# Row sums, normalisation and linear attention of a two-layer network in one loop over chunks, and weight loads moved beside the slot picking

## The chip, the core and the metric

The program runs on one core of a Trainium2 chip. Its engines work side by side and wait for one another through semaphores: TensorE (PE; PEld is its loading of the stationary operand), VectorE (DVE), ScalarE (ACT), GpSimd (POOL) and SyncE (SP), which here only issues transfers. Each engine works off its own instructions in the order written. The metric is the device time of the whole program in microseconds (us), the median of several executions.

## The reference

Four layers follow one another on 4 x 1024 tokens of width 128: a Gaussian-biased attention, a mixture of 64 experts with 6 per token, a linear attention with its feed-forward part, and a mixture of 8 experts with 2 per token. Around each layer stands `x = x + layer(layernorm(x))`. The change lies between the second layer's end and the third layer's attention:

```python
y = jnp.zeros_like(xf).at[tok].add(contrib * wf[:, None])      # six expert rows per token, summed
...
x = x + _L0_ffn_ref(_layernorm(x, axis=-1), ...)
x = x + _L1_attn_ref(_layernorm(x, axis=-1), ...)
...
def linear_attn(q, k, v):                                      # inside _L1_attn_ref
    q = jax.nn.softmax(q * scale, axis=-1)
    k = jax.nn.softmax(k * scale, axis=-2)
    context = jnp.einsum('bhnd,bhne->bhde', k, v)
    return jnp.einsum('bhnd,bhde->bhne', q, context)
h = layer_norm(x, ln1_g, ln1_b)                                # x is normalised already: a second time
...
x = x + attn @ wo + bo
h = layer_norm(x, ln2_g, ln2_b)
x = x + jax.nn.gelu(h @ w_ff1 + b_ff1) @ w_ff2 + b_ff2
```

## The kernel before

The 4096 tokens are 32 tiles of 128 rows; a chunk is four tiles (`CH`), so there are eight chunks (`NC`), and a batch of 1024 tokens is two of them. `X` holds the residual, `XO` its normalised copy. The program is a row of blocks; each ends when all engines have reached its end. The blocks that matter here:

- `pick_slots`: VectorE alone finds, by eight rounds of MAX8 and MATCH_REPLACE8 over 128 x 2048 keys (L1160, L1161), the tokens of each of the 64 experts. TensorE turns the list at the end. SyncE and GpSimd have nothing in this block.
- `routed_experts`: GpSimd gathers token rows, TensorE multiplies, GpSimd scatters weighted rows to a buffer in memory (`pick_rows`), six per token.
- `combine`: SyncE loads the six rows of each token chunk by chunk (`yk`, 1.5 MB each, four buffers), then the third layer's weights (`w8`) and the fourth layer's expert weights (`w7`). VectorE sums the six (`reduce_sum`, L1485), adds them to X (L1493), and takes statistics (L1479). When all eight chunks are done it finishes the statistics of all 32 tiles at once, GpSimd raises the variances to the power -1/2 (L1397), VectorE writes XO (L744) and takes the statistics of XO, and GpSimd takes their power.
- `linear_attention`: GpSimd first splits the `w7` weights into two parts (`do_split`, L1422 and L1426), then adds a bias to XO (L1594). VectorE normalises XO to `h` (L744), TensorE turns it (L1607), ScalarE copies it with scale and bias (L1695), TensorE makes k (L1614) and q, v (L1618). VectorE takes the maxima of q and subtracts them (L1767, L1773), ScalarE takes the exponential, VectorE sums and divides (L1782 to L1787), TensorE turns q (L1628). For each batch of two chunks VectorE takes the maximum of k (L1794), ScalarE the exponential, TensorE turns it (L1638) and forms the context (L1645), VectorE masks it (L1802), TensorE applies it (L1654) and projects (L1661), VectorE adds the result to XO and takes statistics (L1810, L1814). The order is written by hand in one `body` per engine, and a batch's later steps stand one batch behind. At the end one power of 32 values per row (L1397) closes the block.
- `feed_and_experts`: feed-forward part and the fourth layer. SyncE begins it with the loads `w10`; its first VectorE instruction is L2325.

`Steps` counts an engine's own instructions, so that a dependent one waits for the one before.

## Time and profile before

| What | us |
|---|---|
| median of 3 runs (1731.84 to 1739.59) | 1733.74 |
| the profiled execution | 1732.53 |
| its span, first to last instruction | 1730.7 |
| pick_slots, about | 1010 to 1058 |
| routed_experts, to the first row sum | 1058 to 1202 |
| row sums and normalisation (`combine`), from the first sum | 1202 to 1288 |
| linear attention | 1288 to 1413 |
| feed-forward part and fourth layer | 1413 to 1731 |

Over the whole span PE is busy 74%, DVE 68%, ACT 45% and POOL 22%. These are averages over stages with different limits, so each stage is read by itself. Times in the rows count from the span's start.

### The profile page before, as it was taken

What the parts mean: (1) busy time and instruction counts of PE and PEld (TensorE: products, weight loads), DVE (VectorE), ACT (ScalarE), POOL (GpSimd) and SP (SyncE); (2) the same over time, 40 slices, a digit from 0 to 9 for tenths busy, and PEclk for the clock granted to TensorE, in tenths of its full rate; (3) what the DMA queues carried; (4) which work ended last, traced back from release to release, by engine and by line L of the source; (5) the groups of instructions that cost most, each with busy time, mean ns of one, the idle gap of its engine ahead of it and who ended that gap; (6) DMA issues with size and microseconds to landing.
All of it is one profiled execution on the core that took longest, in us unless ns stands there. A gap on an engine that the chain in (4) does not pass through costs nothing. (4 is left out here: it accounts for less than half of the span.)

```text
span 1730.7 us, 29767 instructions
## 1 busy us (share of the span) xinstructions
PE 1279.8 (74%) x9389; PEld 733.4 (42%) x9389; DVE 1180.5 (68%) x2840; ACT 774.7 (45%) x1044; POOL 384.0 (22%) x530
## 2 busy tenths in 40 slices
PE   4779999999998999999985821651007749928993
PEld 2344444444443434444343511541005537727883
DVE  3568899899988878999516885322966545554555
ACT  1111777777777767777872300000003324304441
POOL 0221111111111001110022101551042032773552
PEclk9865999999999979999998855555558869958997
DMA  2001110011111111111100103543600000112224
GB/s 63 0 0 47 48 40 32 33 41 48 49 49 49 48 48 49 48 48 48 48 12 25 49 23 79 127 99 141 233 15 1 0 6 5 46 49 61 69 71 159
DMA packets 64214, 91.24 MB, mean 53 GB/s; under 512 B 11058, under 2 KB 43164, under 8 KB 64075
## 3 DMA queue, kind: packets, MB, share of 16 engines
q1 hardware_dynamic: 57195, 76.43, 12.8%
q0 software_dynamic: 6880, 13.02, 3.2%
q8 instruction: 79, 1.29, 0.3%
q14 instruction: 60, 0.49, 0.1%
HBM read 42.00 MB, written 49.05 MB: 53 GB/s over the span
## 5 line engine op out<-in xcount | busy, mean ns | idle before, releaser
L711 DVE TENSOR_REDUCE mx<-psum 128x1 f32<-128x512 f32 x1024 | 630.5, 682 | 78.8 <-PE psum L559 77.8
L666 ACT ACTIVATE probs<-psum 128x1024 f32<-128x1024 f32 x512 | 519.2, 1026 | 165.8 <-PE psum L583 159.2
L559 PE MATMUL psum<-akT,aqT 32*128 32x512 f32 x1024 | 396.2, 530 | 12.4 <-DVE mx L711 7.7
L599 PE MATMUL psum<-probs,vaug 128*32 128x256 f32 x4096 | 331.3, 402 | 0.1
L583 PE MATMUL psum<-aqT,akT 32*128 32x512 f32 x1024 | 262.2, 507 | 8.7 <-DMA aqT<-mT 4.8
L559 PEld LDWEIGHTS psum<-akT,aqT 32*128 32x128 f32 x1024 | 177.0, 193 | 74.9 <-DVE mx L711 54.8
L583 PEld LDWEIGHTS psum<-aqT,akT 32*128 32x128 f32 x1024 | 97.5, 187 | 217.2 <-issue 160.6
L301 POOL TENSOR_TENSOR scaled<-qkv,qscale 128x256 f32<-128x256 f32 x16 | 9.8, 615 | 580.2 <-ACT akT L651 580.2
L599 PEld LDWEIGHTS psum<-probs,vaug 128*32 128x32 f32 x4096 | 85.5, 110 | 124.8 <-issue 73.3
L1607 PE MATMUL psum<-ident,h 128*128 128x128 f32 x32 | 5.3, 292 | 124.3 <-DVE h L744 124.3
L2032 POOL DMA_INDIRECT pair_rows<-yo,dest x71 | 69.4, 977 | 78.7 <-DVE dest L2484 74.1
L1296 ACT ACTIVATE silu<-psum 88x512 f32<-88x512 f32 x8 | 4.7, 593 | 168.6 <-PE psum L1323 168.6
L2023 POOL DMA_INDIRECT slot_rows<-slotrows,slot x64 | 62.6, 978 | 28.7 <-issue 16.9
L2492 DVE TENSOR_TENSOR hid<-sil,psum 128x256 f32<-128x256 f32 x71 | 29.9, 421 | 53.6 <-ACT sil L2304 52.1
L1695 ACT ACTIVATE h1T<-psum,l_ln 128x512 f32<-128x512 f32 x8 | 6.2, 772 | 132.4 <-PE psum L1607 132.3
L1485 DVE TENSOR_REDUCE ysumt<-yk 128x128 f32<-128x768 f32 x32 | 43.9, 1433 | 24.2 <-DMA yk<-pick_rows 24.2
L1607 PEld LDWEIGHTS psum<-ident,h 128*128 128x128 f32 x32 | 4.2, 150 | 126.2 <-issue 125.7
L2304 ACT ACTIVATE sil<-psum 128x256 f32<-128x256 f32 x71 | 27.3, 384 | 54.9 <-PE psum L2202 54.9
L2221 PE MATMUL psum<-down,hidT 128*128 x284 | 46.8, 287 | 0.0
L1397 POOL TENSOR_TENSOR mv_all<-mv_all,neg_half 128x32 f32<-128x32 f32 x3 | 16.3, 5446 | 136.1 <-DVE mv_all L758 136.1
L795 POOL TENSOR_TENSOR X<-X,bo 128x512 f32 x8 | 9.9, 1267 | 146.5 <-DMA bo<-in_bo 146.5
L1275 POOL DMA_INDIRECT pick_rows<-yo,didx x32 | 31.7, 991 | 35.9 <-DVE yo L1371 24.9
(322 smaller groups left out, 2112.8 us busy)
## 6 DMA issues: line engine op xcount, KB each, us to landing
slot_rows<-pads SPq DMA_DIRECT2D x32, 585.0 KB, 4.2
pick_rows<-zeros SPq DMA_DIRECT2D x48, 256.0 KB, 2.1
yk<-pick_rows SPq DMA_DIRECT2D x8, 1536.0 KB, 9.1
xg<-slot_rows SPq DMA_DIRECT2D x71, 65.0 KB, 1.8
token_rows<-xrow SPq DMA_DIRECT2D x8, 512.0 KB, 2.8
XO<-pair_rows SPq DMA_DIRECT2D x8, 512.0 KB, 4.4
w1b<-in_w1T SPq DMA_DIRECT2D x8, 352.0 KB, 4.4
w3b<-in_w3T SPq DMA_DIRECT2D x8, 352.0 KB, 5.1
```

The lines of the kernel that those rows point to most:

```text
L559: last = e.matmul(bank[:], qT[u % NG][r, i * P:(i + 1) * P], kT[u % NG][r, c * 512:(c + 1) * 512], start=True, stop=True)
L583: last = e.matmul(scores[:, n % 2, j, :], kT[g][r, kt * P:(kt + 1) * P], qT[g][r, hf * QH:(hf + 1) * QH], start=True, stop=True)
L599: last = e.matmul(ctxp[h * R:(h + 1) * R, q], vaug[g][:, kt, h, :], probs[:, (2 * k + h // 2) % SLOTS, h % 2, q], start=(kt == 0 and part ...
L666: a.activation(probs[:, n % SLOTS, :, :], scores[:, n % 2, :, :], ACT.Exp)\
L711: dve.reduce_max(mx[:, h, i, c:c + 1], bank[:], X_AXIS).then_inc(tp_free, 1)
L1275: pool.indirect_dma_start(out=t["ybuf"], out_offset=bass.IndirectOffsetOnAxis(ap=didx[i][:, k:k + 1], axis=0), in_=yo[i][:, k, :], in_offs ...
L1485: last = dve.reduce_sum(ysum[:, i % 2, k, :], yk[:, i, k, :].rearrange("p (s d) -> p d s", s=K0), X_AXIS)
L2023: pool.indirect_dma_start(out=t["slots"], out_offset=bass.IndirectOffsetOnAxis(ap=slot[:, c * CH + k, a:a + 1], axis=0), in_=rows[:, c % R ...
L2032: pool.indirect_dma_start(out=t["ypair"], out_offset=bass.IndirectOffsetOnAxis(ap=dest[:, n % (2 * YB):n % (2 * YB) + 1], axis=0), in_=yo[ ...
L2221: last = e.matmul(bank, hidT[:, n % 2, i * P:(i + 1) * P], w_down[:, bass.ds(expert[n] * F1 + i * D, D)], start=False, stop=(i == 1))
L2304: a.activation(sil[:, n % 2, :], ps[2 + n % 2][:, 0:F1], ACT.Silu).then_inc(sl, 1)
L2492: dve.tensor_tensor(hid[:, n % 2, :], sil[:, n % 2, :], ps[2 + n % 2][:, F1:2 * F1], ALU.mult)\
```

## The change

`combine` and `linear_attention` become one function, `combine_and_attend`, with one loop over chunks, written out without hardware loops. In turn i VectorE normalises chunk i-1, works on q of chunk i-2 and sums the rows of chunk i; the steps of a batch stand between. Statistics are finished chunk by chunk. XO's own statistics are not measured: its mean is zero and its variance follows from that of X, by a reciprocal and one more instruction (`ms[:, 2]`); GpSimd's power takes both variances of a chunk (8 values per row), and ScalarE, not VectorE, scales XO to `h`. The bias is added per chunk, and the last statistics are finished per batch. All transposes of h and q share one bank, `ps[4]`. The loads `w7` to `w10` and the split go to `pick_slots`, whose SyncE and GpSimd were empty; the buffers are allocated earlier for that.

```diff
@@ pick_slots
+        @block.sync
+        def _(sp):
+            t["w7"]["load"](sp)
+            for w in ("w8", "w9", "w10"):
+                load_weights(sp, t[w])
+        @block.gpsimd
+        def _(pool):
+            t["w7"]["do_split"](pool)
...
-def combine(nc, t, sem, ps):
...
-def linear_attention(nc, t, sem, ps):
+def combine_and_attend(nc, t, sem, ps):
...
         @block.gpsimd
         def _(pool):
-            t["w7"]["do_split"](pool)
...
+            for i in range(NC + 4):
+                if there(i - 1):
+                    c = i - 1
+                    pool.wait_ge(h_r, c + 1)
+                    xc = XO[:, tiles(c), :]
+                    pool.tensor_tensor(xc, xc, bo[:].unsqueeze(1).broadcast_to([P, CH, D]), ALU.add)\
+                        .then_inc(biased, 1)
+                if there(i):
+                    pool.wait_ge(own, (i + 1) * DEV_STEPS)
+                    v = ms[:, 1:3, tiles(i)]
+                    pool.tensor_tensor(v, v, t["neg_half"][:, 0:2 * CH].rearrange("p (a k) -> p a k", a=2),
+                                       ALU.pow).then_inc(rst, 1)
...
         @block.tensor
...
+            for i in range(NC + 3):
+                if there(i - 3):
+                    turn_q(i - 3)
+                if there(i - 1):
+                    turn(i - 1)
+                if ended(i - 2) is not None:
+                    turn_k(ended(i - 2))
+                if ended(i - 3) is not None:
+                    apply(ended(i - 3))
+                if there(i - 1):
+                    project(i - 1)
+                if ended(i - 2) is not None:
+                    context(ended(i - 2))
+                if ended(i - 3) is not None:
+                    output(ended(i - 3))
...
         @block.scalar
...
+            for i in range(NC + 3):
+                if there(i - 3):
+                    copy_q(i - 3)
+                if there(i - 1):
+                    normalise_again(i - 1)
+                if ended(i - 2) is not None:
+                    exp_k(ended(i - 2))
+                if there(i - 1):
+                    copy_h(i - 1)
+                if there(i - 2):
+                    values_and_exp_q(i - 2)
+                if ended(i - 2) is not None:
+                    copy_exp_k(ended(i - 2))
+                if ended(i - 3) is not None:
+                    copy_applied(ended(i - 3))
+                if there(i - 1):
+                    copy_k(i - 1)
...
         @block.vector
...
+            def add_rows(c):
+                dve.wait_ge(ld[c % YB], 16 * (c // YB + 1))
+                for k in range(CH):
+                    last = dve.reduce_sum(ysum[:, k, :], yk[:, c % YB, k, :].rearrange("p (s d) -> p d s", s=K0),
+                                          X_AXIS)
...
+                s.do(dve.reciprocal(vrec[:], ms[:, 1, tiles(c)]))
+                s.done(dve.tensor_scalar(ms[:, 2, tiles(c)], vrec[:], -EPS, 1.0 + EPS, ALU.mult, ALU.add))
...
+            for i in range(NC + 4):
+                if there(i - 1):
+                    normalise(i - 1)
+                if ended(i - 3) is not None:
+                    context(ended(i - 3))
+                if ended(i - 2) is not None:
+                    maxima_k(ended(i - 2))
+                if there(i - 2):
+                    less_maxima(i - 2)
+                if ended(i - 4) is not None:
+                    add(ended(i - 4))
+                if there(i):
+                    add_rows(i)
+                if there(i - 2):
+                    softmax_q(i - 2)
+                if ended(i - 4) is not None:
+                    statistics(ended(i - 4))
...
@@ feed_and_experts
         def _(sp):
-            load_weights(sp, t["w10"])
```

`there(c)` says that chunk c exists; `ended(c)` is the batch that chunk c ends, or nothing.

VectorE at the row sums, in the program before: sums (L1485), the add to X and statistics, without any of the attention's work between them.

```order
L1485 TENSOR_REDUCE ysumt<-yk 128x128 x4
L1479 BN_STATS stats<-X 128x6 x4
L1493 TENSOR_TENSOR X<-X,ysumt 128x512
L1485 TENSOR_REDUCE ysumt<-yk 128x128 x4
L1479 BN_STATS stats<-X 128x6 x4
L1493 TENSOR_TENSOR X<-X,ysumt 128x512
```

VectorE after the sums and statistics of chunk 3, in the changed program; `qd`, `qn` and `qs` belong to q, `cmat` is the masked context of the first batch.

```order
L1733 TENSOR_REDUCE qd<-qe 128x16
L1734 RECIPROCAL qd<-qd 128x16
L1737 TENSOR_TENSOR qn<-qe,qd 128x512
L1709 TENSOR_SCALAR XO<-X,mean_dev 128x128 x4
L1749 RECIPROCAL krec<-ksum 128x1
L1750 SCALAR_TENSOR_TENSOR cmat<-psum,krec,l_block 128x128
L1718 TENSOR_REDUCE qm<-psum 128x8 x2
L1724 TENSOR_TENSOR qs<-psum,qm 128x128 x4
L1688 TENSOR_REDUCE ysumt<-yk 128x128 x4
L1693 TENSOR_TENSOR X<-X,ysumt 128x512
```

Between two groups of four sums there stand now the softmax of one chunk, the normalisation of the next, and a batch's step.

GpSimd around the split in the program before: it stands behind the two powers of `combine`, at the head of `linear_attention` and ahead of the bias.

```order
L1397 TENSOR_TENSOR mv_all<-mv_all,neg_half 128x32 x2
L1436 UNCONDITIONAL_BRANCH
L1586 UNCONDITIONAL_BRANCH
L1422 CAST gateup7high<-gateup 128x2048 x2
L1426 TENSOR_TENSOR gateup7low<-gateup,gateup7high 128x2048 x2
L1590 UNCONDITIONAL_BRANCH
L1590 ISA
L1594 ISA
L1594 TENSOR_TENSOR XO<-XO,l_bo 128x1024
```

GpSimd around the split in the changed program: behind the last key rows of the gate, ahead of the first gather.

```order
L948 TENSOR_TENSOR keyrow<-mask,tokv 128x256
L886 UNCONDITIONAL_BRANCH
L1158 UNCONDITIONAL_BRANCH
L1427 CAST gateup7high<-gateup 128x2048 x2
L1431 TENSOR_TENSOR gateup7low<-gateup,gateup7high 128x2048 x2
L1136 UNCONDITIONAL_BRANCH
L1254 UNCONDITIONAL_BRANCH
L1265 COPY sidx<-gidx 128x4
L1269 DMA xg<-token_rows,sidx 128x256 x4
```

The split has moved ahead of all of `routed_experts`, into the block in which VectorE picks.

## Rows read from the trace of the kernel before

**Rows 1.** Stages: us; busy us of PE, PEld, DVE, ACT, POOL; PEclk; DMA.
```profile
1058.00:1202.00 144.00, 63.69 (x416) 56.50 (x416) 33.28 (x121) 4.74 (x8) 65.85 (x80) 0.50 0.43 108
...
1301.00:1386.00 85.00, 61.56 (x276) 46.21 (x276) 48.71 (x144) 33.32 (x60) 9.41 (x4) 0.82 0.00 0
```
**Rows 2.** Timeline, 1202 to 1301: start, us, engine, line, what, count, idle before.
```profile
1201.97 5.50 DVE L1485 TENSOR_REDUCE ysumt<-yk 128x128 f32<-128x768 f32 x4 [24.20 <-DMA yk<-pick_rows]
...
1257.77 5.47 POOL L1397 TENSOR_TENSOR mv_all<-mv_all,neg_half 128x32 f32<-128x32 f32 x1 [69.99 <-DVE mv_all L758]
...
1288.25 3.73 POOL L1422 CAST gateup7high<-gateup 128x2048 fp32r<-128x2048 f32 x2 [0.48 <-POOLq L1436]
1288.28 12.80 DVE L744 TENSOR_SCALAR h<-XO,mv_all 128x128 f32<-128x128 f32 x4 [6.02 <-PEq L1436]
...
1292.06 8.95 POOL L1426 TENSOR_TENSOR gateup7low<-gateup,gateup7high 128x2048 fp32r<-128x2048 f32 x2
```
**Rows 3.** Timeline, linear attention, VectorE's steps for one chunk and one batch.
```profile
1308.21 0.76 DVE L1767 TENSOR_REDUCE qm<-psum 128x8 f32<-128x256 f32 x2 [6.10 <-PE psum L1618]
...
1309.00 0.88 DVE L1773 TENSOR_TENSOR qs<-psum,qm 128x128 f32<-128x128 f32 x4
...
1312.55 0.69 DVE L1782 TENSOR_REDUCE qd<-qe 128x16 f32<-128x512 f32 x1 [1.64 <-ACT qe L1710]
...
1313.55 0.69 DVE L1787 TENSOR_TENSOR qn<-qe,qd 128x512 f32<-128x512 f32 x1
...
1339.05 1.28 DVE L1810 TENSOR_TENSOR XO<-XO,psum 128x512 f32 x2
...
1384.21 1.64 DVE L1814 BATCH_NORM_STATS2 stats<-XO 128x6 f32<-128x128 f32 x8
```
**Rows 4.** Timeline, the end of linear attention and the next block's first instruction.
```profile
1303.25 2.07 PE L1614 MATMUL psum<-h1T,l_wk 128*128 128x512 f32 x2 [0.93 <-ACT h1T L1695]
...
1385.78 1.20 DVE L1794 TENSOR_REDUCE km<-k1T 128x1 f32<-128x1024 f32 x1
...
1396.06 3.74 PE L1654 MATMUL psum<-q1T,cmat 128*128 128x512 f32 x4 [0.64 <-DVE cmat L1802]
...
1403.00 1.28 DVE L1810 TENSOR_TENSOR XO<-XO,psum 128x512 f32<-128x512 f32 x2 [6.99 <-PE psum L1661]
...
1407.16 5.44 POOL L1397 TENSOR_TENSOR mv_all<-mv_all,neg_half 128x32 f32<-128x32 f32 x1 [47.05 <-DVE mv_all L758]
...
1413.43 0.25 DVE L2325 COPY bf2rep<-ff_bf 128x128 f32<-128x128 f32 x1 [6.34 <-PEq L1539]
```
**Rows 5.** Timeline, feed-forward part: one chunk's add, statistics' last step, power, next normalisation.
```profile
1436.70 0.69 DVE L2340 TENSOR_TENSOR X<-X,psum 128x512 f32<-128x512 f32 x1 [4.04 <-PE psum L2145]
...
1439.15 0.16 DVE L758 TENSOR_TENSOR mv_all<-tmp 128x4 f32<-128x4 f32 x1
...
1439.42 1.11 DVE L2332 TENSOR_SCALAR h<-XO,mv_all 128x128 f32<-128x128 f32 x4
...
1439.40 1.02 POOL L2016 TENSOR_TENSOR mv_all<-mv_all,neg_half 128x4 f32<-128x4 f32 x1 [7.08 <-DVE mv_all L758]
```
**Rows 6.** Timeline, slot picking: the first round of VectorE.
```profile
1012.63 2.29 DVE L1160 MAX8 firstk<-fold 128x8 f32<-128x2048 f32 x1
...
1015.04 2.28 DVE L1161 MATCH_REPLACE8 work<-firstk,fold 128x2048 f32<-128x2048 f32 x1
```
**Rows 7.** Timeline of SyncE, the last weight issue; transfers, KB and us to landing.
```profile
1233.85 3.01 SPq L1412 DMA_DIRECT2D down<-in_down_w  x1
...
down<-in_down_w SPq DMA_DIRECT2D x1, 0.5 KB, 11.0
```
**Rows 8.** Timeline, the bias on GpSimd and VectorE's instructions beside it.
```profile
1317.05 2.35 POOL L1594 TENSOR_TENSOR XO<-XO,l_bo 128x1024 f32 x1 [12.39 <-DVE h L744]
1317.07 0.69 DVE L1782 TENSOR_REDUCE qd<-qe 128x16 f32<-128x512 f32 x1 [0.22 <-ACT qe L1710]
...
1318.08 1.87 DVE L1787 TENSOR_TENSOR qn<-qe,qd 128x512 f32<-128x512 f32 x1
```

More of the change, by code:

```diff
@@ L1580, in _ @@
+        ended = lambda c: c // CB if 0 <= c < NC and c % CB == CB - 1 else None
+        there = lambda c: 0 <= c < NC
         @block.sync
         def _(sp):
-            for counter in (k_copied, v_copied, q_copied, added):
-                sp.sem_inc(counter, START)
-            load_weights(sp, t["w9"])
+            for c in range(NC):
+                if c >= YB:
+                    sp.wait_ge(summed, c - YB + 1)
+                sp.dma_start(yk[:, c % YB, :, :], y[c]).then_inc(ld[c % YB], 16)
@@ L1754, in _ @@
         @block.vector
         def _(dve):
-            dve.wait_ge(ld, LOADED)
-            def normalise(c, i):
-                normalise_chunk(dve, h[:, i, :, :], XO, mv, c).then_inc(nrm, 1)
+            dve.wait_ge(ld8, LOADED)
+            def add_rows(c):
+                dve.wait_ge(ld[c % YB], 16 * (c // YB + 1))
+                for k in range(CH):
+                    last = dve.reduce_sum(ysum[:, k, :], yk[:, c % YB, k, :].rearrange("p (s d) -> p d s", s=K0),
+                                          X_AXIS)
+                last.then_inc(summed, 1)
+                dve.wait_ge(summed, c + 1)
+                xc = X[:, tiles(c), :]
+                dve.tensor_tensor(xc, xc, ysum[:], ALU.add).then_inc(xs, 1)
+                dve.wait_ge(xs, c + 1)
+                for k in range(CH):
+                    dve.bn_stats(stats[:, c * CH + k, :], X[:, c * CH + k, :]).then_inc(stat, 1)
+                dve.wait_ge(stat, (c + 1) * CH)
+                s = Steps(dve, own, c * DEV_STEPS, alone=True)
+                finish_stats(dve, s, stats[:, tiles(c), :], ms[:, 0:2, tiles(c)], tmp, CH)
+                s.do(dve.reciprocal(vrec[:], ms[:, 1, tiles(c)]))
+                s.done(dve.tensor_scalar(ms[:, 2, tiles(c)], vrec[:], -EPS, 1.0 + EPS, ALU.mult, ALU.add))
+                assert s.n == DEV_STEPS, s.n
@@ L1761, in less_maxima, with normalise @@
+            def normalise(c):
+                dve.wait_ge(rst, c + 1)
+                for k in range(CH):
+                    tile = c * CH + k
+                    last = dve.tensor_scalar(XO[:, tile, :], X[:, tile, :], ms[:, 0, tile:tile + 1],
+                                             ms[:, 1, tile:tile + 1], ALU.subtract, ALU.mult)
+                last.then_inc(xo_r, 1)
             def less_maxima(c):
@@ L1783, in softmax_q @@
                 s.do(dve.reciprocal(qd[:], qd[:]))
-                if not first:
+                if c:
                     dve.wait_ge(q_turned, c)
@@ L1813, in add @@
                 for k in range(TB):
-                    dve.bn_stats(stats[:, b * TB + k, :], XO[:, b * TB + k, :]).then_inc(stat, 1)
-            def body(b, first, last):
-                if not first:
-                    maxima_k(b - 1)
-                less_maxima(b * CB)
-                if not last:
-                    dve.wait_ge(turned, b * CB + 1)
-                    normalise(b * CB + 2, 0)
-                softmax_q(b * CB, first)
-                if not first:
-                    context(b - 1)
-                less_maxima(b * CB + 1)
-                if not last:
-                    dve.wait_ge(turned, b * CB + 2)
-                    normalise(b * CB + 3, 1)
-                softmax_q(b * CB + 1)
-                if not first:
-                    add(b - 1)
@@ L2582, in network @@
             output_projection(nc, t, sem, ps)
+        t["XO"] = sb("XO", [P, NT, D])
+        t["w7"] = expert_weights(nc, t, sb, sem)
+        t["w8"], t["w9"], t["w10"] = (weights(t, sb, sem) for weights in (
+            linear_weights, feed_forward_weights, router_weights))
         with ExitStack() as c:
+            t["w7"]["raw"] = sb("gateup7", [P, E1, 2, F1], F32, c)
             for n, dt in (("slotv", F32), ("tok", F32), ("full", F32), ("gidx", I32)):
@@ L2590, in network @@
             routed_experts(nc, t, sem, ps)
-        t["XO"] = sb("XO", [P, NT, D])
-        t["w7"] = expert_weights(nc, t, sb, sem)
-        t["w8"], t["w9"], t["w10"] = (weights(t, sb, sem) for weights in (
-            linear_weights, feed_forward_weights, router_weights))
-        combine(nc, t, sem, ps)
-        linear_attention(nc, t, sem, ps)
+        combine_and_attend(nc, t, sem, ps)
         feed_and_experts(nc, t, sem, ps)
```

257 lines of the change are left out of this document (76 added, 181 removed).

## The prediction

> **What bounds the kernel now.** I read the page's busy shares first, then a table of busy time by stage, then the timeline of the two stages that the change joins. From the first row sum, at 1201.97, to the first VectorE instruction of the next block, at 1413.43 [rows 2, 4], pass 211.5 us; nothing before or behind this stretch is rewritten, so the gain has to come from it, or from the picking, into which other work is put. The stretch falls into three parts with different limits.
>
> First the row sums: VectorE sums without a pause and TensorE has nothing to do. One chunk's four sums take 5.5 us [rows 2].
>
> Then work in single file. At 1257.77 GpSimd begins a power over 32 values per row that takes 5.47 us, and VectorE has no other work for it. Up to 1288.28 follow the writing of XO, XO's statistics and a second such power. Then four normalisations of VectorE take 12.80 us, because GpSimd's split of the weights (3.73 and 8.95 us) runs at the same time [rows 2]; the same four take 1.11 us elsewhere [rows 5]. The chain thus stands for about 43 us between the end of the sums and 1301.
>
> Then the attention. From 1301 to 1386 TensorE is busy 61.56 of 85 us, VectorE 48.71 and ScalarE 33.32 [rows 1]. No engine is full: VectorE waits for TensorE (6.10 us ahead of the maxima) and for ScalarE (1.64 us ahead of the softmax) [rows 3]. These are waits within one chunk, which other work can fill, and the row sums are such work.
>
> **The change part by part.** The new loop is bound by VectorE if the others keep up, so I add up VectorE's turns.
>
> One chunk's sums, add and statistics: 5.5 us [rows 2]; from the add's start at 1436.70 to the end of the statistics' last step at 1439.31, 2.6 us in a stage that does the same for a chunk [rows 5]; and the two new dependent steps, put at 0.45 from the 0.16 of such a step and about as much again for its hand-over [rows 5]. That is 8.6. Normalising to XO: 1.1 [rows 5]. Maxima of q and their subtraction, 1308.21 to 1309.88: 1.7. Softmax of q, 1312.55 to 1314.24: 1.7 [rows 3]. For a batch: maximum of k 1.4 (1.20 and a small step) [rows 4]; masking the context, two small operations, put at 0.5; adding to XO 1.28; eight statistics 1.64 with some 1.1 for the steps behind them (2.6 less the add's 0.69 and half of 1.64), so 2.7 [rows 3, 5]. Gone from VectorE are the statistics of XO and the second normalisation, which ScalarE now does; added is nothing but the two small steps.
>
> The power now covers 8 values per row. It took 1.02 us for 4 [rows 5] and 5.44 for 32 [rows 4]; by that slope 8 take 1.65, with the hand-over 1.8. In turns 1 and 2 nothing stands between the statistics and the normalisation that waits for this, so VectorE loses 1.8 each time. From turn 3 on the softmax of 1.7 stands there and 0.1 is left.
>
> The turns, in us: turn 0, 8.6. Turn 1, 1.8 + 1.1 + 8.6 = 11.5. Turn 2, 1.8 + 1.1 + 1.7 + 8.6 + 1.7 = 14.9. Turn 3, with the maximum of k, 14.6. Turn 4, with the masking, 13.7. Turn 5, with maximum, add and statistics, 18.5. Turn 6, 13.6. Turn 7, 18.4. Together 113.8.
>
> Do the others keep up? VectorE needs q of chunk c one turn after it has normalised c. Between lie ScalarE's scaling (four pieces as large as VectorE's 1.11, put at 1.1), four transposes (put at 1.1), ScalarE's copy (0.8), in every second turn the product with the context (3.74 at the lower clock, 1.2 GHz [rows 4]), k (2.07 [rows 4]) and q and v, twice as much, 4.1: about 13 us after the normalisation, and it is wanted 13.7 + 1.1 + 1.4 less 1.1 = 15 us after it. So it fits, by some 2 us, even at the lower clock. The sums cover it; without them it would cost 9 to 13 us a chunk.
>
> The bias on GpSimd is 2.35 us for a batch [rows 8], so about 1.2 for a chunk. It starts when ScalarE has scaled, while VectorE is at maxima or sums. Neither is slowed: a reduction beside the bias took its 0.69, whereas the division of q, which reads two tiles, took 1.87 instead of 0.69 [rows 3, 8]. The power doesn't hold VectorE up either: four normalisations beside it took 1.11 [rows 5]. I count nothing for both; if each bias blocked for its whole length, it would be 8 x 1.2 = 10 us.
>
> **The end** isn't covered by sums any more. After turn 7: normalisation 1.1, scaling 1.1, transposes 1.1, the second-last batch's product 3.74, k 2.07, its copy 0.6 and hand-overs 0.3, so the last maximum of k starts at 10. In the kernel before it takes from 1385.78 to 1403.00, 17.2 us, from there to the add of the last batch [rows 4]. Here the exponential of k stands on ScalarE behind the copy of q of chunk 6, which waits for TensorE behind q and v (4.1) and a projection (put at 2): 5.1 later than the maximum allows, and 0.7 more for turning the last q. Then add, statistics and power, 5.8, and 0.8 for the change of block (1412.60 to 1413.43 [rows 4]). That is 39.6. At the higher clock the products would take half: 32.
>
> Sum: 113.8 + 39.6 = 153.4 in place of 211.5, a gain of 58. I give back 1.5 for hand-overs between engines (about 0.1 in each of twelve turns) that the rows don't show one by one: 56.5.
>
> **The loads and the split** leave the path. Before, they cost the 11.7 us by which the first normalisations were late, which are in the 211.5 already. In the picking SyncE's queue was empty: it issues 27 transfers, the slowest 3.01 us, and the last piece of `w7` landed 11.0 us after its issue [rows 7]. So all is there some 15 us into a block of 48 us, and the split's 12.7 ends 20 us before the picking does. Queued behind them are only the next block's first weights and gathers, which wait for the block's end anyway. If the cover were gone, 12.7 us would stand at the end of the block. Dropping `w10` from the head of the next block I cost at nothing: four normalisations and a memory clearing stand there whatever SyncE does.
>
> **The rivals.** *The split slows the picking.* Half of the picking is MATCH_REPLACE8, 2.28 us each, which is shown with two operands [rows 6], and the division of q above waited for a GpSimd operation that reads [rows 8]. If it counts as reading two tiles, VectorE loses up to the split's 12.7 us, about 10 in the mean: 1687. Against it: the first operand is eight values per row, and 2.28 us for 2048 is what MAX8 takes with one operand [rows 6]. No row shows it beside such work.
> The Trainium skill, "SBUF — State Buffer", section "Who interferes with whom", says that a VectorE instruction with two inputs in SBUF and a GpSimd one that reads SBUF exclude each other for the whole length of the first; by that rule the trace's division agrees, and the question is only whether eight values count as an input.
>
> *TensorE becomes the bound.* With 63.69 of 144 us busy it was granted 0.50, which is 1.2 GHz, throughout the routed experts; with 61.56 of 85 it was granted 0.82 [rows 1]. The new loop spreads the same work over more time, so the lower clock is likely. At that level two turns hold some 29 us of TensorE's work (transposes 4.4, k 4.1, q and v 8.2, exponential of k about 2, context 3.8, product 3.74, projection 2 to 4) against VectorE's 32. If waits within TensorE's order add 8 us to that, three to four pairs of turns are 5 us longer each: 1697. For it: the margin of 2 us above. Against it: every wait of TensorE's is for something begun a turn before.
>
> *Engines in step, slower.* The two transposes share one bank, so turn i's transposes wait for q's copy, which waits for the softmax that ends VectorE's turn before. If TensorE then comes a whole turn late with q, VectorE waits in each turn for scaling, transposes, copy, k, q and v and the exponential (1.1 + 1.1 + 0.8 + 2.07 + 4.1 + 1.3 = 10.4): 8 x 10.4 = 83 us more, 1760. It decides where that chain is longer than VectorE's turn; by my sum it is shorter by 2.
>
> *The overlap doesn't come about.* Then only the single file goes: 43 us, less eight statistics by chunk (about 1.5 each more than at once) and the later end: about 1700. It is the far side of the second rival.
>
> **How the numbers follow.** The profiled execution took 1732.53, 1.2 under the median of 1733.74. 1732.53 - 56.5 + 1.2 = 1677. I give the forecast 0.75, the slowed picking 0.10, TensorE as the bound or a lost overlap 0.11, engines in step 0.02, and 0.02 to a result near no change for reasons not seen. The range: below, the end at the higher clock (7 less) and few hand-overs lost, and a bias or power that costs less, 1664; above, TensorE as the bound, 1698. A measurement of this kernel can tell about 0.5%, 8.7 us, from no change; so faster 0.94, same 0.03, slower 0.03.
>
> **What would show it.** Right: from the first sum to the next block's first VectorE instruction about 155 us; VectorE idle below a tenth from the third turn to the eighth; no wait of sums for transfers; MATCH_REPLACE8 still 2.28 us beside the split; 35 to 40 us from the end of the last sums' turn to the next block. Wrong: q's maxima waiting for TensorE in most turns (second or third rival), MATCH_REPLACE8 of 4 us and more (first), normalisations stretched beside the bias or the power, or a granted clock so low in the next block that its 318 us grow.

## The result and the profile after

The changed kernel takes 1666.34 us (median of 10 runs, 1660.62 to 1671.17) against 1733.76 for the kernel before; the ratio is 0.960, with a 95% interval of 0.9571 to 0.9629. That is 67.4 us less; the forecast was 56.5 less, 1677 in a range from 1664 to 1698. The profiled execution took 1676.04 us, with a span of 1674.2.

From the first row sum, at 1212.21, to the next block's first VectorE instruction, at 1357.38, pass 145.2 us where 211.5 passed before [rows 2, 4]: 66.3 less. This stretch is the yardstick of all that follows. The whole time isn't as good a one: in the 14 profiles of this study the slot picking began between 1005.88 and 1030.68 us, although the code ahead of it is the same in all of them. That start follows the granted clock of the first 1000 us, of which TensorE is busy 893 to 899 in every trace: 0.92 where it is earliest, 0.91 in the eight traces from 1007.83 to 1015.85, 0.90 in the four from 1018.38 to 1020.98, and 0.88 where it is latest.

The two parts of the stretch, the turns and the end, in the table by stage of the changed kernel (us; busy us of PE, PEld, DVE, ACT, POOL; granted clock; DMA):

```profile
1212.21:1325.92 113.71, 59.40 (x234) 42.02 (x234) 103.99 (x270) 37.73 (x78) 23.74 (x16) 0.70 0.26 94
1325.92:1357.38 31.46, 17.58 (x86) 12.24 (x86) 17.08 (x62) 10.18 (x19) 6.22 (x5) 0.83 0.00 0
```

In the turns VectorE is busy 103.99 of 113.71 us; in the attention of the kernel before it was 48.71 of 85 [rows 1]. In the last six of the eight turns it is 86.41 of 93.00, so VectorE is idle for 7%, and no sums behind the first wait for a transfer. VectorE's waits of more than 0.2 us from the first sums on (us in total, times, the longest):

```profile
DVE XO L1758 <- PE psum L1595: 5.2, 1, 5.2
DVE qd L1733 <- ACT qe L1643: 4.3, 2, 2.4
DVE XO L1709 <- POOL mean_dev L1521: 4.3, 6, 1.9
DVE bf2rep L2268 <- PEq L1455: 2.2, 1, 2.2
DVE km L1743 <- ACT k1T L1634: 2.0, 1, 2.0
```

Only the third line lies in the turns: the powers, 1.88 and 1.76 us in turns 1 and 2 and next to nothing after. The maxima of q, which waited 6.10 us for TensorE before [rows 3], wait for nothing. The other lines belong to the end, of which these are the steps that count (timeline; start, us):

```profile
1325.95 1.11 DVE L1709 TENSOR_SCALAR XO<-X,mean_dev 128x128 f32<-128x128 f32 x4
...
1329.34 3.62 PE L1588 MATMUL psum<-q1T,cmat 128*128 128x512 f32 x4
...
1332.75 1.72 PE L1547 MATMUL psum<-h1T,l_wk 128*128 128x512 f32 x2
...
1334.31 1.89 PE L1551 MATMUL psum<-l_wqv,h1T 128*128 128x256 f32 x8
...
1335.14 1.22 DVE L1743 TENSOR_REDUCE km<-k1T 128x1 f32<-128x1024 f32 x1 [1.98 <-ACT k1T L1634]
...
1338.95 1.14 ACT L1651 ACTIVATE k1e<-k1T,km 128x1024 f32<-128x1024 f32 x1
...
1342.50 2.05 PE L1580 MATMUL psum<-vtok,ktok 128*128 128x128 f32 x16 [1.11 <-ACT ktok L1656]
...
1346.09 1.98 PE L1588 MATMUL psum<-q1T,cmat 128*128 128x512 f32 x4 [1.10 <-DVE cmat L1750]
...
1351.28 1.28 DVE L1758 TENSOR_TENSOR XO<-XO,psum 128x512 f32<-128x512 f32 x2 [5.24 <-PE psum L1595]
...
1357.38 0.24 DVE L2268 COPY bf2rep<-ff_bf 128x128 f32<-128x128 f32 x1 [2.22 <-PEq L1455]
```

The same product with the context takes 3.62 us at 1329 and 1.98 at 1346; in the kernel before it took 3.74 at this place [rows 4]. The end begins at the lower clock, 1.2 GHz, and goes on at the higher, 2.4 GHz.

The slot picking, with the split beside it. First the timeline, with one load of eight values on VectorE and the split on GpSimd, then VectorE's groups by shape (instructions, busy us, mean ns, idle before):

```profile
1024.33 0.09 DVE L1172 MATCH_VALUE_LOAD work<-firstk,fold 128x8 f32 x1
...
1030.94 3.73 POOL L1427 CAST gateup7high<-gateup 128x2048 fp32r<-128x2048 f32 x2 [18.68 <-DMA down<-in_down_w]
...
1034.75 9.00 POOL L1431 TENSOR_TENSOR gateup7low<-gateup,gateup7high 128x2048 fp32r<-128x2048 f32 x2
```
```profile
L1171 DVE MAX8 firstk<-work 128x8 f32<-128x2048 f32 x4 | 9.2, 2295 | 0.1
L1172 DVE MATCH_REPLACE8 work<-firstk,fold 128x2048 f32<-128x2048 f32 x4 | 9.1, 2275 | 0.0
```

MATCH_REPLACE8 still takes 2.28 us [rows 6]. The picking lasts 47.77 us, from 1019.49 to 1067.26, as before, and the split is over at 1043.75. The trace also shows what the first rival of the prediction left open: the eight values per row are taken in by an instruction of their own ahead of each MATCH_REPLACE8 (MATCH_VALUE_LOAD, 128x8, 0.09 us), and the row of MATCH_REPLACE8 has 128x2048 alone as its input.

### The profile page after: what moved, and what is told of

It is laid out like the page before. It is cut to its first block and busy times, and to the rows that moved or that the text cites. A ratio compares the mean times of both kernels' runs of the same rounds, so it can differ in the third digit from the quotient of the medians.

```text
span 1674.2 us, 29548 instructions
## 1 busy us (share of the span) xinstructions
PE 1293.4 (77%) x9389; PEld 735.6 (44%) x9389; DVE 1161.7 (69%) x2855; ACT 785.9 (47%) x1076; POOL 388.5 (23%) x543
## 5 line engine op out<-in xcount | busy, mean ns | idle before, releaser
L559 PE MATMUL psum<-akT,aqT 32*128 32x512 f32 x1024 | 399.0, 536 | 12.9 <-DVE mx L711 8.3
L559 PEld LDWEIGHTS psum<-akT,aqT 32*128 32x128 f32 x1024 | 177.5, 195 | 75.9 <-DVE mx L711 56.5
L1540 PE MATMUL psum<-ident,h 128*128 128x128 f32 x32 | 8.9, 433 | 58.0 <-ACT h L1623 58.0
L1286 POOL DMA_INDIRECT pick_rows<-yo,didx x32 | 31.7, 991 | 37.5 <-DVE yo L1382 26.6
L1334 PE MATMUL psum<-xgT,w1b 128*88 128x64 f32 x128 | 20.8, 357 | 22.2 <-DVE xgT L1377 22.2
L2164 PEld LDWEIGHTS psum<-down,hidT 128*128 128x128 f32 x284 | 37.4, 192 | 0.0
L1388 DVE TENSOR_TENSOR hid<-silu,psum 88x512 f32<-88x512 f32 x8 | 5.5, 684 | 45.7 <-ACT silu L1307 45.7
```

The lines of the kernel that those rows point to most:

```text
L559: last = e.matmul(bank[:], qT[u % NG][r, i * P:(i + 1) * P], kT[u % NG][r, c * 512:(c + 1) * 512], start=True, stop=True)
L1286: pool.indirect_dma_start(out=t["ybuf"], out_offset=bass.IndirectOffsetOnAxis(ap=didx[i][:, k:k + 1], axis=0), in_=yo[i][:, k, :], in_offs ...
L2164: last = e.matmul(bank, hidT[:, n % 2, i * P:(i + 1) * P], w_down[:, bass.ds(expert[n] * F1 + i * D, D)], start=False, stop=(i == 1))
```

## The experiments

"The stretch" always means first row sum to the next block's first VectorE instruction, in the trace: 211.5 us before, 145.2 in the changed kernel. Ratios are to the kernel before. The edits are shown shortened. "The end" is the part of the stretch behind VectorE's last instruction of turn 7.

**One part alone.** The kernel before, with only the loads and the split moved:

```diff
 (pick_slots)
+        @block.sync
+            t["w7"]["load"](sp)
+            for w in ("w8", "w9", "w10"): load_weights(sp, t[w])
+        @block.gpsimd
+            t["w7"]["do_split"](pool)
 (combine, linear_attention, next block)
-            load_weights(sp, t["w8"])
-            t["w7"]["load"](sp)
-            load_weights(sp, t["w9"])
-            t["w7"]["do_split"](pool)
-            load_weights(sp, t["w10"])
```

> One part of the change alone: the kernel before, with the loads of later weights and the split beside the picking, and everything else as it was. My theory: in the kernel before the first four normalisations of the attention took 12.80 us because of the split and 1.11 us elsewhere, so the 211.5 us from the first row sum to the next block become about 200 (11.7 less), the picking stays as long, and the time is about 0.7% below the kernel before; the other 54 us of the change come from the pipeline. Rival: the normalisations were only the first thing late, and something else (the weights, the first transposes) then takes their place: under 4 us gained.

The stretch is 199.4 us, 12.1 less than before; the picking lasts 47.78. The time is 1728.65 us, ratio 0.9962 (0.9923 to 1.0001): by itself a gain that the time doesn't tell from none. One reason stands in the trace: from the picking's start to the first sum it is 194.2 us here and 191.8 in the kernel before. The first normalisations are back to 1.1 us for four, and GpSimd's bias follows in its place:

```profile
1296.08 2.14 DVE L744 TENSOR_SCALAR h<-XO,mv_all 128x128 f32<-128x128 f32 x8 [6.02 <-PEq L1446]
...
1298.43 2.35 POOL L1600 TENSOR_TENSOR XO<-XO,l_bo 128x1024 f32 x1 [2.86 <-DVE h L744]
```

So my theory held for the stretch, and 54.2 us of it are left to the pipeline.

**The overlap undone.** VectorE sums and measures all chunks, GpSimd takes their powers, then the changed kernel's turns follow without sums:

```diff
+            for i in range(NC):
+                add_rows(i)
             for i in range(NC + 4):
...
-                if there(i):
-                    add_rows(i)
```

> The overlap undone, the rest of the change kept: VectorE sums and measures all eight chunks first and GpSimd takes their eight powers, then the attention's turns follow in their order without sums in them. It asks what the cover of the waits is worth. The prediction said that without the sums as cover a chunk costs 9 to 13 us more: the stretch is 145.2 + 72 to 104 = 217 to 249 us. A milder form, in which VectorE's waits reach over two turns and TensorE's own 9 to 14 us a turn set the pace: 8 x 8.8 of sums + 8 turns of 10 to 12 + an end of 31 = 181 to 197. Rival: the gain came from the end of the single file and the split, not from the overlap: within 15 us of 145.2.

The stretch is 165.5 us, 20.4 more than in the changed kernel; the time is 1687.27 us, ratio 0.9698 (0.9621 to 0.9776). The sums take 69.2 us and what follows 96.3. None of the three expectations came: the prediction's 217 to 249, the milder 181 to 197, and the rival's "within 15 us of 145.2". VectorE's waits after the sums, of this kernel and then of the one before it in this list, show why:

```profile
DVE qd L1733 <- ACT qe L1643: 19.7, 8, 3.6
DVE qm L1718 <- PE psum L1551: 8.0, 1, 8.0
DVE XO L1758 <- PE psum L1595: 5.2, 1, 5.2
DVE krec L1749 <- PE psum L1580: 3.0, 1, 3.0
DVE bf2rep L2268 <- PEq L1455: 2.2, 1, 2.2
DVE km L1743 <- ACT k1T L1634: 1.0, 1, 1.0
```
```profile
DVE qd L1788 <- ACT qe L1716: 17.1, 8, 3.9
DVE qm L1773 <- PE psum L1624: 14.0, 4, 5.9
DVE krec L1807 <- PE psum L1651: 11.4, 4, 8.3
DVE XO L1816 <- PE psum L1667: 7.0, 1, 7.0
DVE bf2rep L2330 <- PEq L1547: 6.3, 1, 6.3
```

Without any sums the turns leave VectorE one wait a chunk, 2.5 us in the mean, for the exponential of q; the maxima wait for TensorE once, at the start. The chain from normalisation to q has had a whole turn by then, and TensorE, now denser, works at a granted clock of 0.85 where the turns with sums had 0.70 in the mean:

```profile
1285.00:1350.00 65.00, 48.88 (x234) 36.37 (x234) 37.41 (x124) 36.25 (x77) 11.51 (x10) 0.85 0.00 1
```

With these two runs the gain of 66.3 us falls into parts. From before to the split moved, 12.1. From there to sums first, 33.8. From there to the changed kernel, 20.4. The 33.8 can be read further from the two traces, though no run has it singly. With the split moved alone the sums take 54.6 us, the single file of powers and statistics 31.7 and the attention 113.0; with sums first it is 69.2, 0 and 96.3. So the single file, less what its work costs by chunk, is worth 17.1 us, and the new order of the attention 16.7. The waits above add up to that last number: 6.0 less for the maxima, 8.4 for the context, 1.8 for the projection and 4.1 at the change of block (behind a power over 8 values in place of 32), against 2.6 more for the exponential of q and 1.0 for the maximum of k.

**What sets the turns.** First less work for VectorE: sums over three of the six rows.

```diff
-  dve.reduce_sum(ysum[:, k, :], yk[:, c % YB, k, :].rearrange("p (s d) -> p d s", s=K0), X_AXIS)
+  dve.reduce_sum(ysum[:, k, :], yk[:, c % YB, k, 0:K0 // 2 * D].rearrange("p (s d) -> p d s", s=K0 // 2), X_AXIS)
```

> The sums take three of the six rows of a token, so half of that part of the computation is left out; nothing else changes. It asks whether VectorE's work sets the length of the turns. My theory: a chunk's four sums fall from about 5.85 us to about 3.0, and q is ready some 5 us before VectorE wants it (in the turn at 1262 the products of q and v end at 1272.2, the maxima are wanted at about 1277.7), so all of it is gained: 8 x 2.85 = 23 us, the stretch 122. First rival: TensorE has only the 2 us to spare that the prediction gave it, so 16 us at most, and VectorE then waits for the projections of q in the later turns. Second rival: the transfers of the rows set the pace: about 0.

The stretch is 119.6 us, 25.6 less; the time is 1644.84, ratio 0.9451 (0.9389 to 0.9514). The turns fall from 13.7 and 18.2 us to 10.1 and 14.7, the eight together by 27.6, while the end grows by 2.1 to 33.5 (granted clock 0.77 in place of 0.83). The maxima of q wait in none of the turns. The four sums take 2.09 us instead of 5.50, which is less than half. VectorE's work sets the turns, and TensorE keeps up with turns 3.5 us shorter.

Then more work for TensorE: useless products of k in each turn but the last, four or ten.

```diff
                 e.matmul(ps[1][:], wk[:], hT[:, c % 2, :], start=True, stop=True).then_inc(kmm, 1)
+                if c < NC - 1:
+                    for _ in range(4):
+                        e.matmul(ps[0][:], wk[:], hT[:, c % 2, :], start=True, stop=True)
```

> In each turn but the last TensorE does four more products of k, whose result nobody reads, between k and q. A product of k took 1.02 us at the higher clock and 2.07 at the lower, so this adds 4 us a turn at the higher and 8 at the lower. My theory: TensorE has some 5 us to spare in the turns at the higher clock, so only the first two turns grow, by up to 5 us each, and the granted clock rises earlier, which gives back about 2 us in the end (the product with the context there took 3.62 us and later ones 1.98): the stretch 143 to 155 us. Rival, the 2 us of the prediction: seven turns grow by 2 to 6 us each: 160 to 187.

> The same with ten more products of k in each turn but the last: 10 us more a turn at the higher clock, 20 at the lower. My theory: this is over the spare time of some 5 us, so TensorE sets the pace and each of seven turns grows by about 5 us, the first two by up to 17: the stretch 185 to 215 us, and VectorE waits for the projections of q in every turn. Rival, in which TensorE's place in the chain matters little: under 165 us.

With four the stretch is 145.7 us: every turn is as long as in the changed kernel but the one behind the first products, 0.5 us longer. The rival with 2 us to spare falls; my theory's range held, though it had the first two turns grow by up to 5 us each. The time, though, is 1687.49 us (1668.23 to 1689.99), ratio 0.9694 (0.9624 to 0.9765), 21 above the changed kernel: in the profiled execution 11.2 of the 12.9 us more lie ahead of the picking, in code that is the same, and this is the trace with the lowest granted clock there, 0.88. Why it is the lowest isn't known.

With ten the stretch is 159.4 us, 14.3 more, and the time 1684.58, ratio 0.9702 (0.9658 to 0.9746). My theory had 40 to 70 more. The rival's range, under 165, holds, but not its reason, that TensorE's place in the chain matters little: the maxima wait 5.21 us for TensorE once, then 0.69 twice, and the masking of the context waits 2.2 to 3.9 us. The stage that begins 20 us after the first sum, 3 us into the first of the added products, shows what I had missed:

```profile
1232.89:1258.89 26.00, 22.72 (x76) 12.43 (x75) 17.96 (x47) 9.13 (x21) 5.84 (x4) 1.00 0.30 113
```

The granted clock is 1.00 there, in the changed kernel 0.67 in the stage at the same distance from the first sum. With the added work the clock is higher, and the work that was there gets faster: for chunk 1, k takes 1.12 us here and 2.07 in the changed kernel, the four transposes 0.60 and 1.12.

**The split's cover.** First the split four times over in the picking:

```diff
-            t["w7"]["do_split"](pool)
+            t["w7"]["do_split"](pool, 4)
```

> The split is done four times over beside the picking. One split took 12.73 us and ended at 1043.75, the picking ended at 1067.26. My theory: it costs the picking nothing however long it runs beside it (MATCH_REPLACE8 stays 2.27 us and MAX8 2.29), and the cover ends when the picking does: the fourth split ends at about 1043.75 + 38.2 = 1082, so the next block's first gathers and the program are about 14.5 us later than in the changed kernel. Rival: the split slows the picking a little all along: then the picking itself ends later than 47.8 us after its first instruction.

The time is 1685.99 us, ratio 0.9709 (0.966 to 0.9758). From the start of the picking to the first row sum it is 207.6 us instead of 192.7: 14.9 more, as forecast. MAX8 and MATCH_REPLACE8 keep their 2295 and 2275 ns. The medians lie 19.7 us apart, so some 5 of them lie elsewhere. And the picking itself lasts 53.92 us, 6.15 more, and that I had not forecast. It is in four small steps behind the eight rounds: a copy takes 0.82 us in place of 0.18, and three scalings now stand beside the last subtraction of the third split and the casts of the fourth (GpSimd, then VectorE):

```profile
1056.31 9.00 POOL L1432 TENSOR_TENSOR gateup7low<-gateup,gateup7high 128x2048 fp32r<-128x2048 f32 x2
1065.38 3.72 POOL L1428 CAST gateup7high<-gateup 128x2048 fp32r<-128x2048 f32 x2
1069.18 8.94 POOL L1432 TENSOR_TENSOR gateup7low<-gateup,gateup7high 128x2048 fp32r<-128x2048 f32 x2
```
```profile
L1184 DVE TENSOR_SCALAR tok<-slotv 128x32 f32<-128x32 f32 x1 | 2.3, 2342 | 0.0
...
L1185 DVE TENSOR_SCALAR gidx<-tok 128x32 int32<-128x32 f32 x1 | 1.9, 1914 | 0.0
L1186 DVE TENSOR_SCALAR full<-slotv 128x32 f32<-128x32 f32 x1 | 1.8, 1801 | 0.0
```

Each takes 0.18 us in the changed kernel. The first begins at 1063.01 and ends at 1065.35, with the subtraction; the other two end with one cast each. They cost nothing more here, since the gathers wait for the split's end anyway.

Then the split back in the pipeline's block, with the loads still early:

```diff
 (pick_slots)
-            t["w7"]["do_split"](pool)
 (combine_and_attend, gpsimd)
+            t["w7"]["do_split"](pool)
             pool.wait_ge(ld8, LOADED)
```

> The changed kernel with the split of the weights put back at the head of GpSimd's work in the pipeline's block; the loads stay beside the picking. The question is what the move of the split is worth once the loads are early. My theory by the trace of the changed kernel: GpSimd is idle for 22.54 us ahead of its first power, at 1221.38, and the block begins at about 1205; the split's 12.73 us end at about 1218, 3 us early, so the stretch from the first sum to the next block stays within 2 us of 145.2. Rival: the split there holds up VectorE's first sums (5.50 us a chunk) and the first power, as it held up the normalisations in the kernel before: up to 12.7 us more.

The stretch is 147.6 us, 2.4 more; the time is 1668.32, ratio 0.960 (0.9529 to 0.9672). That is just outside the 2 us of my theory and far from the rival's 12.7. The split is over before the first power; the first sums take 5.62 us instead of 5.50, and the add behind them 1.07 instead of 0.69. So of the move it is the early loads that matter; the split could stand in either place at nearly the same time. Of the 2.4 us, 1.8 lie in the end, whose code is the same. There the clock was granted at 0.76 instead of 0.83, and TensorE's work on the last context took 3.78 us instead of 2.05:

```profile
1336.05 3.78 PE L1577 MATMUL psum<-vtok,ktok 128*128 128x128 f32 x16 [1.11 <-ACT ktok L1653]
```

**The end.** Two steps in another order, nothing left out:

```diff
 (vector)
                     normalise(i - 1)
+                if i < NC + 3 and ended(i - 5) is not None:
+                    statistics(ended(i - 5))
...
-                if ended(i - 4) is not None:
-                    statistics(ended(i - 4))
+            statistics(B - 1)
 (scalar)
+                if i == NC + 1:
+                    exp_k(B - 1)
                 if there(i - 3):
                     copy_q(i - 3)
```

> Two steps of the end put in another order, nothing added or left out. The statistics of a finished batch (2.6 us on VectorE) stand behind the next normalisation instead of ahead of it, and in the last batch ScalarE takes the exponential of k ahead of the copy of q of chunk 6. My theory: the end is a chain through the engines' queues. The first takes 2.6 us from ahead of the last normalisation; in the second the maximum of k was ready at about 1336.7 in the changed kernel and the exponential began at 1338.95, so some 2 us: the stretch from the first sum to the next block 145.2 - 4.6 = 140.6 us. Rival, in which the end is set by TensorE's products alone: the statistics only move from one side of TensorE's chain to the other and the copy of q becomes the wait: within 1.5 us of 145.2.

The stretch is 142.3 us, 2.8 less instead of 4.6; the time is 1664.09, ratio 0.9616 (0.958 to 0.9652), no difference that the time can show. Neither theory nor rival: the last turn is 2.5 us shorter, as the statistics are gone from it, but the end gets only 0.6 shorter in place of 2. The product with the context now begins 4.23 us after the normalisation instead of 3.39, as the masking stands behind the statistics:

```profile
1311.55 1.11 DVE L1711 TENSOR_SCALAR XO<-X,mean_dev 128x128 f32<-128x128 f32 x4 [0.16 <-POOL mean_dev L1521]
...
1315.78 3.78 PE L1588 MATMUL psum<-q1T,cmat 128*128 128x512 f32 x4 [0.63 <-DVE cmat L1752]
```

**A version that beats both.** VectorE sets the turns and GpSimd is idle for most of each, so GpSimd adds rows 3 to 5 to rows 0 to 2, a turn ahead:

```diff
 (gpsimd)
+                c = i + 1
+                if there(c):
+                    if i:
+                        pool.wait_ge(xo_r, i)
+                    pool.wait_ge(ld[c % YB], 16 * (c // YB + 1))
+                    v = yk[:, c % YB, :, :]
+                    pool.tensor_tensor(v[:, :, 0:K0 // 2 * D], v[:, :, 0:K0 // 2 * D],
+                                       v[:, :, K0 // 2 * D:K0 * D], ALU.add).then_inc(paired, 1)
 (vector, chunks 1 to 7)
+                rows = K0 // 2
+                dve.wait_ge(paired, c)
...
+                    last = dve.reduce_sum(ysum[:, k, :], yk[:, c % YB, k, 0:rows * D]
+                                          .rearrange("p (s d) -> p d s", s=rows), X_AXIS)
```

> For chunks 1 to 7 GpSimd adds rows 3 to 5 of a token to rows 0 to 2, a turn ahead, and VectorE sums three rows instead of six; GpSimd begins each addition when VectorE has normalised. Everything is computed. My theory: with sums over half the rows the turns fell from 13.7 and 18.1 us to 10.1 and 14.5, so seven turns gain 3.5 each, some 24, less 2 in a colder end: the stretch 120 to 126 us. The addition is three times a bias in size (1.27 us), so about 3.8 us on an engine that is idle most of a turn, beside maxima and reductions, which work of GpSimd didn't stretch. Rival: it falls beside small copies and scalings, which the split held up (0.18 us became 1.80 to 2.34 in the run with the split four times), and beside additions of two tiles: 2 to 4 us lost in each turn, so the stretch 135 to 150.

The stretch is 124.7 us and the time 1652.84, ratio 0.954 (0.9509 to 0.9571). That lies in the range of my theory. The eight turns take 8.3 us more than with half the sums, and the end 3.2 less. Of the 8.3, 3.4 are the six rows of chunk 0, and nearly all the rest is lost at one step in five of the turns, shown here in turn 1:

```profile
1225.21 2.09 DVE L1702 TENSOR_REDUCE ysumt<-yk 128x128 f32<-128x384 f32 x4
1225.38 3.44 POOL L1519 TENSOR_TENSOR yk<-yk 128x1536 f32<-128x1536 f32 x1 [1.24 <-DVE XO L1723]
...
1227.34 2.03 DVE L1707 TENSOR_TENSOR X<-X,ysumt 128x512 f32<-128x512 f32 x1
```

The reduction beside GpSimd's addition isn't stretched; the add of two tiles, 0.69 us elsewhere, takes 2.03.

Both together:

> Both of these together: GpSimd adds pairs of rows, and the end in the other order. My theory: the gains add up, since one lies in the turns and the other behind them: the stretch 116 to 122 us, and the time some 4% below the changed kernel's stretch share, about 1640 us. Rival: with turns of 10 us the statistics and the exponential of k no longer stand on the longest chain, and only the larger of the two gains is left: 120 to 126.

The stretch is 123.9 us, only 0.9 less: the rival, as the end lost 1.5 us of the 2.4 that turns 5 to 7 gained. The time is 1645.76 us, ratio 0.9503 (0.9467 to 0.9539). Against 0.960 (0.9571 to 0.9629) for the changed kernel the intervals lie apart, so this version is faster than both kernels. The 7 us between its median and that of the pairs alone aren't in the stretch.

Then the statistics behind the masking and the maxima, and in a second run three useless products in TensorE's idle time ahead of the last transposes:

```diff
-                if i < NC + 3 and ended(i - 5) is not None:
-                    statistics(ended(i - 5))
...
+                if i < NC + 3 and ended(i - 5) is not None:
+                    statistics(ended(i - 5))
```
```diff
 (tensor)
                     turn_q(i - 3)
+                if i == NC:
+                    for _ in range(3):
+                        e.matmul(ps[0][:], wk[:], hT[:, (NC - 2) % 2, :], start=True, stop=True)
```

> The pairs and the end's order as in the run before, but the statistics of a finished batch now stand behind the masking of the context and the maxima instead of ahead of them. In both runs with the end in the other order TensorE's product with the context waited for the masking, behind the statistics: it began 4.22 us after the last normalisation, and 3.39 in the changed kernel. My theory: that took back about 0.9 us of the gain, in the end and once in the turns, so the stretch is 123.9 - 1 to 2 = 122 to 123 us, and the time is that of the run before or slightly less. Rival: the product's start isn't on the longest chain: 123.5 to 124.5.

> As the last, and TensorE does three products of k, whose result nobody reads, where it is idle ahead of the last chunk's transposes (4.04 us in the changed kernel). It asks whether the granted clock sets the length of the end: the product with the context took 3.78 us there and 1.98 later, and k 1.92 against 1.02. My theory: three products (3 to 6 us) keep TensorE busy and the products behind them run at the higher clock, 1.8 + 0.8 us less, or 1 us more if they delay the transposes by 2 and the clock stays: the stretch 119.5 to 121.5 us in the first case, 123 to 125 in the second. Rival: the end hangs on the queues alone, so a faster product is waited out elsewhere: no change within 0.7 us.

The stretches are 124.2 and 124.4 us, the times 1646.19, ratio 0.9491 (0.9456 to 0.9525), and 1649.88, ratio 0.9493 (0.946 to 0.9526): nothing gained by either. Both stretches are what the rivals had. In the first the end does fall from 31.8 to 30.1 us, but turn 6 grows from 13.5 to 15.6. GpSimd's addition there waits behind a power for the later statistics, and so comes to stand beside the add:

```profile
1272.44 3.42 POOL L1519 TENSOR_TENSOR yk<-yk 128x1536 f32<-128x1536 f32 x1
...
1272.92 3.48 DVE L1709 TENSOR_TENSOR X<-X,ysumt 128x512 f32<-128x512 f32 x1
...
1275.82 1.71 POOL L1525 TENSOR_TENSOR XO<-XO,l_bo 128x512 f32<-128x512 f32 x1
```

The second doesn't answer its question, although its number is the rival's. The product with the context, which it was to make faster, takes 1.88 us in both, and in both the work on the last context is slow again, 3.37 and 3.68 us where 2.05 was seen. What the granted clock gave at one place of the end it took at another.

## Why the prediction was right, and where it was off

**The turns.** Forecast 8.6, 11.5, 14.9, 14.6, 13.7, 18.5, 13.6 and 18.4, together 113.8. Measured 9.0, 11.7, 14.8, 14.5, 13.7, 18.2, 13.6 and 18.2, together 113.7. The costs by row, the two waits of 1.8 us for the power and the claim that VectorE bounds the loop held. Single turns were off by up to 0.4 us both ways, so that the sum's 0.1 is in part luck. The 1.5 us put aside for hand-overs weren't needed.

**The end.** This is the term that was mis-sized: 39.6 us forecast, 31.5 measured, and these 8.1 us are most of the distance between 56.5 and 66.3. I had named 32 for the higher clock, and taken the lower. The maximum of k came 9.2 us after the turns (forecast 10), the exponential 13.0 (16.5), the last add 25.4 (33.0), the next block 31.5. From the maximum to the last add, then, 16.1 us passed in place of 23.0 (17.2 + 5.1 + 0.7): the granted clock is 1.00 in that part, and it was 0.60 in the 17.2 us of the kernel before from which the term was taken. q and v took 1.89 us instead of 4.1, the last product with the context 1.98 instead of the 3.74 of [rows 4], the transposes of k 1.06 and the last context 2.05, where the kernel before took 1.94 and 3.78. Other runs with the same code in the end show the clock's part: 33.3 us with the split in the loop (granted 0.76) and 33.5 with half the sums (0.77), against 30.3 to 31.5 at 0.83 to 0.85 in the changed kernel, the split four times, four products and the pairs. The 32 came near for a mixed reason, as the first products of the end ran at the lower clock (3.62 us) and it had all at the higher. The measured time lies near the lower end of the range, which was put there for this.

**TensorE's spare time.** The prediction gave it 2 us, worked out at the lower clock. Four more products a turn cost 0.5 us in all, and turns 3.5 us shorter were kept. "The lower clock is likely" held only in part: the mean of the turns was 0.70, with products at 3.41 and projections of k at 1.02 us a few us apart. The second rival rested on this, and it didn't come about.

**What the sums cover.** "Without them it would cost 9 to 13 us a chunk" was wrong: undone, the overlap costs 20.4 us in all, 2.5 a chunk. I had added up the chain from normalisation to q as if it began when VectorE asks for q; in the new order it begins a turn ahead. The overlap is therefore worth less than a third of the gain, and its loss gave about 1687, not about 1700 as the rival said. The forecast didn't suffer, since its sum went over VectorE's work and not over waits saved.

**The loads and the split.** They cost 12.1 us of the stretch before (forecast 11.7), and little or nothing now: from the picking's start to the first sum it is 192.7 us, 191.9 to 194.2 in the other traces with early loads and the split done once, and 191.8 in the one trace of the kernel before. The last piece of `w7` was there 11.5 us after the first issue (forecast 15), the split ended 23.5 us ahead of the picking's end (forecast 20). The rival that it slows the picking is refuted with some 35 us of split beside MAX8 and MATCH_REPLACE8. What it did hold up, when it ran on, are small scalings, 0.18 us to 2.34. The Trainium skill, "SBUF — State Buffer", section "Who interferes with whom", has copies and `tensor_scalar` among the operations that can take the ports shared with GpSimd, reductions as free of it on this chip, and instructions with two inputs in SBUF as exclusive with GpSimd's reads. The runs agree with it in these rows: 2.34 us for the scaling, 2.09 for the reduction that wasn't stretched, 3.48 for the add. They differ in one: a division of two tiles beside GpSimd's power kept its 0.69 us (last section). The eight values per row of MATCH_REPLACE8 held nothing up.

**Bias and power** slowed nothing, as forecast: in the turns the normalisations kept 1.11 us and the sums 5.50 to 5.65. The rivals of engines in step and of no change didn't come about; the maxima of q waited for TensorE in no turn.

What stays open: why the granted clock differs between executions of the same code ahead of the picking, which moves the picking's start by up to 25 us, and why it falls where it does in the end. The split of the 33.8 us into 17.1 and 16.7 is read from two traces and not shown by a run of its own.

## What to carry to other kernels

Where work without dependencies is put into a chain's waits, add up the busiest engine's turns; that sum was right to 0.1 us (each turn to 0.4), while the estimate of the waits saved was off by a factor of four. Take from the trace what each added GpSimd instruction stands beside: here reductions and MAX8 kept their time, while small scalings and adds of two tiles waited for its casts, subtractions and additions. Products at the end of a loop should be priced at both granted clocks, and the two values kept as the ends of the range.

## What the runs showed of the hardware

Ten more products in each turn but the last, about 9 us of work each time at the higher clock, lengthened the eight turns and the end by 14.3 us in all, while the granted clock rose to 1.00 in most stages. A sum over three rows took 2.09 us for four tiles and one over six 5.50, so 2.6 times as long for twice the data. GpSimd's power didn't hold up a division of two tiles on VectorE, while GpSimd's additions stretched such steps; with the pairs, third turn:

```profile
1242.63 1.65 POOL L1530 TENSOR_TENSOR mean_dev<-mean_dev,neg_half 128x8 f32<-128x8 f32 x1 [3.12 <-DVE mean_dev L1716]
...
1243.46 0.69 DVE L1751 TENSOR_TENSOR qn<-qe,qd 128x512 f32<-128x512 f32 x1
```

In the changed kernel SyncE's issue behind the transfer of `down` took 6.22 us where those behind it took 0.4:

```profile
1020.65 1.14 SPq L1417 DMA_DIRECT2D down<-in_down_w  x1
1021.85 6.22 SPq L870 DMA_DIRECT2D l_wk<-in_l_wk  x1
```
